# Multiplications of constants put into the waits of a four-layer decoder's TensorE program

## The chip, the cores and the metric

The kernel runs on one core of a Trainium2 chip. The metric is the device time of one execution in microseconds, the median of several runs. The profile is of one execution, recorded by the hardware profiler.

## The reference

A decoder of four layers works on `x` of 8 sequences, 112 rows and 256 columns, all float32. Each layer is a self attention, a cross attention to a context of 375 rows and 192 columns, and a feed-forward part. After each of the twelve parts comes `x = layernorm(x + part(x))`. Cut to what matters here:

```python
# L0, L1 and L3 cross attention (16 heads of 16), L3 with an MLP behind it
q, k, v = x @ Wq + bq, ctx @ Wk + bk, ctx @ Wv + bv
out = softmax(clip_or_mask(q @ k.T) * scale) @ v
# L2 cross attention: rows of Q and K divided by their norms, then a second layernorm
K = K / maximum(sqrt(sum(K * K, -1)), 1e-12)
# L0 and L1 feed-forward: top 2 of 8 experts for each row, 256 -> 1024 -> 256
# L2 feed-forward: rows and weights rounded to int8, one product 256 x 256
# L3 feed-forward: gated layer and three layers of 1024 hidden columns
```

## The kernel before, in words

Each engine has its own instruction stream, written out by hand, and semaphores order the engines among each other. The twelve parts follow one another on one core. The set order of the TensorE stream is what matters around this change: an instruction that waits for a semaphore holds back all that stands behind it on the same engine.

The attentions are software pipelines over the 8 sequences (called batches `b`). `cross_steps` calls a `step` for each batch, and in the cross attentions for each of four groups `g` of four heads: `scores` (L1145) of the current group, `transposes` (L1158) and `values` (L1172) of groups two and three steps back, and between them the projections of the next batch (`q_in` L1118, `keys` L1126, `value_rows` L1132) and the end of an earlier one (`output_rows` L697, `output_columns` L703, `project_rows` L710, and `rows_t` L691, which turns the normalised rows). When there is no next batch the pipeline drains: steps 8 and 9 hold only the ends of batches 6 and 7. `hidden` (L1181) and the second product (L1190) belong to the MLP of the cross attention in L3.

The cross attention of L2 (`cross_normed`) has three steps a batch. Its `key_sums` (L1355) forms the squared norms of the keys: six matmuls of 128 x 125 with one column of ones, each recorded as two instructions. VectorE reads three columns of the result (`key_sums` of VectorE).

The expert layers (`experts`) begin with routing: `route_logits` (L1090), `route_ranks` (L1098 to L1101), transposes of the weights (L1473), the biases (L1479), and then for every tile of rows `turned` (L1490), `up` (L1501) and `down` (L1514), whose weights come by DMA. They end with `rows_t` of the 8 batches, which follow gathers on GpSimd. The quantised layer of L2 (`quantised`, L1549, L1556) runs over pairs of batches, with VectorE in front of each product and behind it.

A float32 matmul is recorded as two instructions, a transpose as one.

Of the kernel before, what the change touches and what calls it, by code (L numbers as in the profile page):

```python
# [22 lines left out]
ALU = mybir.AluOpType  # L23
# [189 lines left out]
def decoder(nc, ctxT, mask, x, consts, ffn_small, packs, ring_dram, moe_up, moe_dn, out):  # L213
    ctx = ExitStack()
    with ctx:
# [460 lines left out]
        def _(pe):  # L676
# [8 lines left out]

            def rows_t(sub, b, p, ps=TL):
# [60 lines left out]
            def diff(sub):  # L747
# [88 lines left out]
                def step(b, g, p, back, more, one, two):  # L836
# [4 lines left out]
                    if back[0]:  # L841
                        if two:
                            pe.wait_ge(ln_dve, START + 3 * ln_unit(sub, b - 2) + 1)
                        maxima(b)
                        scores_t(b, p)
                    if one:
                        if back[0]:
                            pe.wait_ge(anm_done, at(sub, "n1", b, 1))
                        else:
                            pe.wait_ge(ln_dve, START + 3 * ln_unit(sub, b - 2) + 1)  # L850
# [6 lines left out]
                    if two:  # L857
                        if not more:
                            pe.wait_ge(sv_done, at(sub, "s1", B - 1, 1))
                        rows_t(sub, b - 2, p, OT)  # L860
# [9 lines left out]
            def causal(sub):  # L870
# [17 lines left out]
                def step(b, g, p, back, more, one, two):  # L888
# [15 lines left out]
                    if two:  # L904
                        if more:
                            pe.wait_ge(sv_done, at(sub, "s1", b + 1, 1))
                        rows_t(sub, b - 2, p, bank[5])
# [5 lines left out]
            def rope(sub):  # L913
# [48 lines left out]
                def step(b, g, p, back, more, one, two):  # L962
# [23 lines left out]
                    if two:  # L986
                        rows_t(sub, b - 2, p, bank[5])
# [116 lines left out]
            def cross(sub):  # L1104
# [56 lines left out]

                def values(b, g, p):
# [41 lines left out]
                q_in(0, 0, bank[5])  # L1204

                def route(b, g):
# [10 lines left out]
                    bank0_reads += 1  # L1217

                def step(b, g, p, back, more, one, two):
# [4 lines left out]
                    if g == 0:  # L1224
# [13 lines left out]
                        elif two:  # L1238
                            project_out(b - 2)
                    if g == 1:  # L1240
# [7 lines left out]
                        if back[2]:  # L1248
                            transposes(*back[2], 1)
                        if back[0] and not sub.mlp:  # L1250
# [13 lines left out]
                    if g == 2:  # L1264
# [8 lines left out]
                        if back[2]:  # L1273
                            transposes(*back[2], 1)
                        if back[0]:
# [7 lines left out]
                        if two and not sub.mlp:  # L1283
                            if back[0]:
                                pe.wait_ge(cv_done, at(sub, "c3", b, 2))
# [5 lines left out]
                    if g == 3:  # L1291
# [8 lines left out]
                        if back[2]:  # L1300
                            transposes(*back[2], 1)
                        if back[0] and sub.mlp:
                            pe.wait_ge(cv_done, at(sub, "c3", b, 2))
                            value_rows(b, p, 2, TL)
                        if (one or two) and back[0]:
                            pe.wait_ge(cv_done, at(sub, "c3", b, 3))
                        if two and sub.mlp:
                            rows_t(sub, b - 2, p)
                        if one:
                            if two:  # L1310
# [6 lines left out]
                        if one:  # L1317
                            output_columns(sub, b - 1)
# [1987 lines left out]
```

## Time and profile before

| | us |
|---|---|
| median of 3 runs | 2008.54 |
| lowest and highest run | 1997.43, 2016.37 |
| the profiled execution, its own time | 1994.87 |
| its span, first to last instruction | 1993.0 |
| TensorE busy with matmuls | 1639.7 |
| VectorE, ScalarE, GpSimd busy | 935.7, 693.1, 426.8 |

The granted clock of TensorE is told as a share of its full speed of 2.4 GHz; the share of 0.50 is its lower level of 1.2 GHz. A mean of 0.89 over a stretch is a mixture of the two.

### The profile page before, as it was taken

How to read it: one execution, taken by the hardware profiler on the slowest of the kernel's cores; microseconds unless marked ns; L12 is line 12 of the kernel's file. 1: busy time of each engine (PE TensorE's matmuls, PEld its weight loads, DVE VectorE, ACT ScalarE, POOL GpSimd, SP SyncE). 2: the span in 40 equal slices, each digit the busy share in tenths (PEclk: the TensorE clock that was granted, in tenths of full speed). 3: DMA queues.
4: the chain of work that ended last, by engine and by line, in shares of the span. 5: the costliest groups of instructions: out<-in, count | busy, mean ns of one | idle time of the engine just before them, and what ended most of it. 6: DMA issues, size and time to landing. Idle time of an engine off the chain costs nothing.

```text
span 1993.0 us, 40139 instructions
## 1 busy us (share of the span) xinstructions
PE 1639.7 (82%) x14330; PEld 1303.4 (65%) x14330; DVE 935.7 (47%) x2522; ACT 693.1 (35%) x1618; POOL 426.8 (21%) x683
## 2 busy tenths in 40 slices
PE   7977887779965879897697689993697999889998
PEld 6865555569964656565596456662585667679887
DVE  3544565520114646666310551335444555655765
ACT  2325554313312335443122114450463544321110
POOL 1224564600015421111000433331121000000100
PEclk9989998869987989987699688886798998989999
DMA  8001000059950000000496100000001000013232
GB/s 355 1 1 39 13 12 6 29 218 325 320 196 24 1 26 22 15 7 11 179 325 242 35 28 13 18 7 31 1 1 49 13 12 6 23 43 106 85 122 67
DMA packets 38811, 150.87 MB, mean 76 GB/s; under 512 B 5760, under 2 KB 16640, under 8 KB 27136
## 3 DMA queue, kind: packets, MB, share of 16 engines
q1 hardware_dynamic: 36352, 143.33, 20.9%
q0 software_dynamic: 2304, 5.51, 0.9%
q8 instruction: 94, 1.54, 0.3%
q14 instruction: 61, 0.50, 0.1%
HBM read 129.02 MB, written 19.79 MB: 75 GB/s over the span
## 4 chain that ended last, share of the span: by engine, by line
PE 66%; DVE 11%; issue 9%; ACT 6%; DMA 4%; POOL 3%; DVEq 0%; SPq 0%; ACTq 0%; POOLq 0%
PE bank L1501 6%; PE bank L1514 5%; PE bank L1158 5%; PE bank L1145 4%; PE bank L1461 4%; PE bank L1462 4%; PE bank L1463 4%; PE bank L1172 3%; PE bank L710 3%; PE bank L1132 3%; ACT arena L1846 2%; PE bank L719 2%; DMA xrow<-slots 2%; PE bank L1374 1%; PE bank L697 1%
## 5 line engine op out<-in xcount | busy, mean ns | idle before, releaser
L1846 ACT ACTIVATE arena<-big,nm 112x375 f32<-112x375 f32 x384 | 218.7, 603 | 89.2 <-DVE big L2570 31.1
L1158 PEld LDWEIGHTS bank<-cst,arena 112*125 112x125 f32 x1152 | 161.8, 199 | 75.4 <-issue 45.0
L1158 PE MATMUL bank<-cst,arena 112*125 112x112 f32 x1152 | 183.9, 290 | 6.2 <-ACT big L1856 4.8
L2846 POOL TENSOR_TENSOR mv<-mv,cst 112x1 f32<-112x1 f32 x104 | 23.5, 226 | 693.3 <-DVE mv L2043 693.1
L691 PE MATMUL bank<-cst,xln 112*128 112x112 f32 x176 | 44.8, 347 | 140.8 <-DVE xln L2049 117.5
L1967 ACT ACTIVATE htile<-bank,wup 128x128 f32<-128x128 f32 x280 | 79.7, 368 | 178.2 <-PE bank L1501 178.2
L2579 DVE COPY big<-bank 125x448 f32<-125x448 f32 x160 | 96.4, 622 | 92.9 <-PE bank L1158 92.6
L1501 PE MATMUL bank<-xtile,wup 128*128 128x128 f32 x1120 | 134.0, 279 | 0.2
L691 PEld LDWEIGHTS bank<-cst,xln 112*128 112x128 f32 x176 | 22.5, 174 | 168.4 <-DVE xln L2049 116.5
L1501 PEld LDWEIGHTS bank<-xtile,wup 128*128 128x128 f32 x1120 | 131.0, 196 | 1.1 <-DVE xtile L2659 1.0
L1514 PE MATMUL bank<-wdn,htile 128*128 128x256 f32 x560 | 126.3, 379 | 0.0
L1657 ACT COPY xT<-bank 128x224 f32<-128x224 f32 (+1 forms) x96 | 33.3, 346 | 262.1 <-PE bank L691 256.3
L1856 ACT COPY big<-bank 125x448 f32<-125x448 f32 x128 | 67.5, 529 | 159.8 <-PE bank L1158 159.7
L2671 DVE COPY yrow<-bank 128x256 f32<-128x256 f32 x35 | 14.9, 425 | 221.4 <-PE bank L1514 221.4
L2570 DVE TENSOR_SCALAR_CACHE_REDUCE big<-bank 112x375 f32<-112x375 f32 x192 | 96.3, 544 | 36.5 <-PE bank L1145 32.7
L1132 PE MATMUL bank<-wat,ctxb 96*125 96x256 f32 x288 | 83.2, 414 | 36.5 <-ACT big L1831 29.0
L1514 PEld LDWEIGHTS bank<-wdn,htile 128*128 128x128 f32 x560 | 104.0, 190 | 12.7
L3003 POOL TENSOR_SCALAR arena<-arena,c_lo 112x375 f32<-112x375 f32 x64 | 98.0, 1544 | 61.9 <-ACT c_lo L1850 61.8
L1145 PE MATMUL bank<-big,arena 32*112 32x375 f32 x768 | 99.4, 555 | 9.2 <-POOL arena L2994 5.7
L2003 ACT ACTIVATE tmp<-bank,ffs 128x448 f32<-128x448 f32 x48 | 30.5, 636 | 183.2 <-PE bank L1463 183.2
L3119 POOL DMA_INDIRECT route<-slots,arena x24 | 23.5, 977 | 296.4 <-DMA slots<-yrow 290.9
L1132 PEld LDWEIGHTS bank<-wat,ctxb 96*125 96x125 f32 x288 | 51.0, 198 | 49.8 <-ACT big L1831 35.9
(343 smaller groups left out, 3564.5 us busy)
## 6 DMA issues: line engine op xcount, KB each, us to landing
wup<-in_moe_up SPq DMA_DIRECT2D x35, 1028.0 KB, 7.3
wdn<-in_moe_dn SPq DMA_DIRECT2D x35, 1024.0 KB, 6.2
vspace<-in_ring SPq DMA_DIRECT2D x40, 512.0 KB, 3.9
slots<-mlpw SPq DMA_DIRECT2D x11, 1024.0 KB, 25.3
ctxb<-in_ctxT SPq DMA_DIRECT2D x32, 281.2 KB, 3.0
xrow<-slots SPq DMA_DIRECT2D x35, 128.0 KB, 5.1
slots<-yrow SPq DMA_DIRECT2D x35, 128.0 KB, 7.1
wat<-in_pack SPq DMA_DIRECT2D x1, 2464.5 KB, 11.7
```

Of the source, the lines that this page charges most:

```text
L1132: mm = pe.matmul(out[0:KT, 0:DM], ctxb[:, p, k, t * KT:(t + 1) * KT], wv[:, k, :], start=(k == 0), stop=(k == 1))
L1145: pe.matmul(bank[j][0:T, 0:S2], c_qm[rows, p, g // 2, g % 2, :], c_kT[rows, p, g // 2, :], start=True, stop=True).then_inc(cs_ready, 1)
L1158: mm = pe.transpose(bank[4 + (3 * g + t) % 2][0:KT, j * T:(j + 1) * T], c_pr[:, g, j, t * KT:(t + 1) * KT], ident[0:T, 0:T])
L1461: pe.matmul(out, weights[0], rows[0], start=start, stop=False)
L1462: pe.matmul(out, weights[0], rows[1], start=False, stop=False)
L1463: return pe.matmul(out, weights[1], rows[0], start=False, stop=stop)
L1501: mm = pe.matmul(bank[2 + 2 * (g % 2) + m // 4][:, m % 4 * ROWS:(m % 4 + 1) * ROWS], wup[:, g % 3, k * HID + 128 * m:k * HID + 128 * m + 1 ...
L1514: mm = pe.matmul(bank[6 + g % 2][:, 0:DM], htile[:, g % 2, k, :], wdn[:, g % 3, k * DM:(k + 1) * DM], start=(k == 0), stop=(k == 7))
L1846: nc.scalar.activation(c_pr[:, g, j, :], c_sc[:, g % 2, j, :], ACT.Exp, bias=nm[:, p, h:h + 1], scale=-1.0).then_inc(cexp_done, 1)
L2570: ins = dve.tensor_scalar(c_sc[:, g % 2, j, :], bank[j][0:T, 0:S2], -CLAMP if sub.clip else LOWEST, CLAMP if sub.clip else -LOWEST, ALU.ma ...
L2579: dve.tensor_copy(c_pts[:, g % 2, t, :], bank[4 + (3 * g + t) % 2][0:KT, 0:4 * T]).then_inc(ct1_done, 1)
L3003: ins = nc.gpsimd.tensor_scalar(c_pr[:, g, j, :], c_pr[:, g, j, :], c_lo[:, p, h:h + 1], 1.0, ALU.max, ALU.min)
```

## The change

A new helper `warm(out, n)` issues one matmul of 128 x 128 constants (`rhsT`, a weight that is loaded at the start) with `n` columns of the same constants into a bank of PSUM that nothing reads before it is written again. Calls of it stand in front of TensorE instructions that wait for another engine:

- in the loops of the cross attentions of L0, L1 and L3 (`warm_turns`, which first waits until the bank's earlier contents were copied out): after `transposes(..., 1)` of groups 1, 2 and 3, 512 columns in L0 and 192 or 256 in L1 and L3, and 256 in front of `rows_t`;
- in their drains (`idle`), three at their openings, and in the drains of the self attentions of L0, L1 and L2;
- in the expert layers: in the routing, in front of the first tile of the second such layer, and in front of the last two `rows_t`;
- in the quantised layer, four in front of each of its two waits per pair.

Over the whole execution these are 32 calls with 512 columns, 157 with 256 and 31 with 192. Apart from it, `key_sums` multiplies by 64 columns of ones instead of one, and VectorE takes every 64th column of the result.

```diff
@@ new helper
+            def warm(out, n):
+
+                pe.wait_ge(ffn_small_in, 16)
+                pe.matmul(out[:, 0:n], f("rhsT")[:, 0:128], f("rhsT")[:, 0:n], start=True, stop=True)
...
@@ diff, step (causal and rope have 4 - 2 * one calls of 256 ahead of rows_t when not back[0])
+                        if not more:
+                            warm(bank[4], 512)
+                            warm(bank[4], 512)
                         maxima(b)
...
                         else:
+                            for _ in range(4):
+                                warm(bank[4], 512)
                             pe.wait_ge(ln_dve, START + 3 * ln_unit(sub, b - 2) + 1)
                         output_columns_d(b - 1)
...
                             pe.wait_ge(sv_done, at(sub, "s1", B - 1, 1))
+                            if not back[0]:
+                                warm(bank[4], 512)
+                            if not one:
+                                warm(bank[4], 512)
                         rows_t(sub, b - 2, p, OT)
...
@@ cross
+                def warm_turns(b, g, p, n):
+
+                    wait_tile(pe, sub, b, g, 0)
+                    warm(bank[4 + (3 * g + 2) % 2], n)
...
+                for _ in range(3):
+                    warm(bank[1], 256)
...
+                def idle(b, n):
+
+                    if isinstance(b, int) and b >= B:
+                        pe.wait_ge(cmax_ready, at(sub, "c16", B - 1, 16))
+                        for _ in range(n):
+                            warm(bank[3], 256)
...
@@ cross, step, g == 1
                             transposes(*back[2], 1)
+                        if back[0] and back[2] and not sub.mlp:
+                            warm_turns(*back[2], 512 if sub.clip else 192)
...
@@ cross, step, g == 2
                             transposes(*back[2], 1)
+                        if back[0] and back[2]:
+                            warm_turns(*back[2], 512 if sub.clip else 192)
...
                         if two and not sub.mlp:
+                            idle(b, 4)
                             if back[0]:
+                                warm_turns(*back[2], 256)
                                 pe.wait_ge(cv_done, at(sub, "c3", b, 2))
                             rows_t(sub, b - 2, p)
...
@@ cross, step, g == 3
+                        if back[0] and back[2] and sub.mlp:
+                            warm_turns(*back[2], 192)
+                        elif back[0] and back[2]:
+                            warm_turns(*back[2], 512 if sub.clip else 256)
                         if back[0] and sub.mlp:
                             pe.wait_ge(cv_done, at(sub, "c3", b, 2))
                             value_rows(b, p, 2, TL)
+                        if back[0] and back[2] and sub.mlp:
+                            warm_turns(*back[2], 256)
...
                         if two and sub.mlp:
+                            idle(b, 3)
                             rows_t(sub, b - 2, p)
                         if one:
+                            idle(b, 3 if not sub.mlp else 1)
...
@@ cross_normed, key_sums
-                            mm = pe.matmul(out[0:KT, t:t + 1], n_ksq[:, m, t * KT:(t + 1) * KT], c("ones")[:, 0:1],
+                            mm = pe.matmul(out[0:KT, 64 * t:64 * t + 64], n_ksq[:, m, t * KT:(t + 1) * KT], c("ones")[:, 0:64],
...
@@ experts
                 route_logits(n, 2, router)
+                for _ in range(8 if n else 4):
+                    warm(bank[3], 256)
                 route_ranks(n, 2)
 
+                for _ in range(0 if n else 10):
+                    warm(bank[3], 256)
...
                 pe.wait_ge(dn_done, db + B)
+                for _ in range(8 if n else 0):
+                    warm(bank[3], 256)
                 turned(0)
...
                 for t in range(B):
+                    if t >= B - 2:
+                        for _ in range(3):
+                            warm(bank[3], 256)
                     rows_t(sub, t, t % 2, bank[t % 2])
...
@@ quantised, the loop over pairs: four of 256 at its top, and
+                    for _ in range(4):
+                        warm(OT, 256)
                     for p in range(2):
                         rows_t(sub, b0 + p, p)
...
@@ VectorE, key_sums
-                    dve.tensor_scalar(n_rk[:, p, 0, :], bank[4][0:KT, 0:3], 1e-24, None, ALU.max).then_inc(nk_ready, 1)
+                    dve.tensor_scalar(n_rk[:, p, 0, :], bank[4][0:KT, 0:192].rearrange("p (t e) -> p t e", e=64)[:, :, 0], 1e-24, None, ALU.max).then_inc(nk_ready, 1)
```

In the loop of the cross attention of L0 the TensorE stream has, in the part of group 2 behind the scores, the turned scores (arena to bank4 and bank5), the keys and a row of the values (both to bank7), and `rows_t` (from xln). Before:

```order
L1158 MATMUL bank4<-cst,arena 125x112 x4
L1267 ISA
L1126 MATMUL bank7<-ctxb,wat1 128x375 x2
L514 REGISTER_ALU
L1158 MATMUL bank5<-cst,arena 125x112 x4
L1277 REGISTER_ALU
L1132 MATMUL bank7<-wat1,ctxb 125x256 x2
L1285 REGISTER_ALU
L688 REGISTER_ALU
L691 MATMUL bank7<-cst,xln 128x112 x2
```

And with the change, where the same lines have other numbers:

```order
L1176 MATMUL bank4<-cst,arena 125x112 x4
L1303 ISA
L1144 MATMUL bank7<-ctxb,wat1 128x375 x2
L514 REGISTER_ALU
L1176 MATMUL bank5<-cst,arena 125x112 x4
L512 REGISTER_ALU
L689 MATMUL bank4<-ffs 128x512
L1315 REGISTER_ALU
L1150 MATMUL bank7<-wat1,ctxb 125x256 x2
L689 MATMUL bank4<-ffs 128x256
L693 REGISTER_ALU
L696 MATMUL bank7<-cst,xln 128x112 x2
```

The constants (ffs) are multiplied ahead of the value rows, which wait for the keys' bank, and ahead of `rows_t`, which waits for the value rows' bank; nothing else changed its place.

In the drain of the same part and the routing behind it, TensorE had, from `rows_t` of batch 6 to the weights' transposes:

```order
L691 MATMUL bank7<-cst,xln 128x112 x2
L1172 MATMUL bank6<-big,vspace 32x112 x12
L1098 MATMUL bank0<-arena,cst 112x16
L1099 MATMUL bank0<-arena,cst 112x16
L697 MATMUL bank7<-cst,arena 112x128 x4
L703 MATMUL bank7<-cst,arena 128x112 x2
L710 MATMUL bank7<-wat1,big 112x256 x2
L691 MATMUL bank7<-cst,xln 128x112 x2
L1090 MATMUL bank0<-ffs,xT 112x8 x4
```

With the change, from the same `rows_t` on:

```order
L689 MATMUL bank3<-ffs 128x256 x4
L696 MATMUL bank7<-cst,xln 128x112 x2
L1195 MATMUL bank6<-big,vspace 32x112 x12
L1116 MATMUL bank0<-arena,cst 112x16
L1117 MATMUL bank0<-arena,cst 112x16
L689 MATMUL bank3<-ffs 128x256 x3
L702 MATMUL bank7<-cst,arena 112x128 x4
L689 MATMUL bank3<-ffs 128x256
L708 MATMUL bank7<-cst,arena 128x112 x2
L689 MATMUL bank3<-ffs 128x256
L715 MATMUL bank7<-wat1,big 112x256 x2
L689 MATMUL bank3<-ffs 128x256 x4
```

Every instruction that waits there has one to four multiplications of constants in front of it.

## Rows read from the trace of the kernel before

**Rows 1.** Cores: span, mean clock. Page: TensorE's busy time, its clock in 40 slices.

```profile
core 0: 1993.0 us, clock 0.890
...
PE 1639.7 (82%) x14330; PEld 1303.4 (65%) x14330; DVE 935.7 (47%) x2522; ACT 693.1 (35%) x1618; POOL 426.8 (21%) x683
...
PEclk9989998869987989987699688886798998989999
```

**Rows 2.** Busy times by stretch: length, busy (count) of each engine, then PEclk, DMA.

```profile
132.00:160.00 28.00, 18.74 (x74) 14.14 (x74) 7.51 (x23) 4.35 (x10) 4.74 (x9) 0.70 0.16 56
195.00:378.00 183.00, 147.28 (x1403) 105.61 (x1402) 111.81 (x285) 100.44 (x228) 101.76 (x94) 0.93 0.05 13
378.00:432.00 54.00, 31.34 (x194) 23.49 (x193) 20.69 (x85) 5.93 (x14) 13.39 (x17) 0.59 0.38 144
585.00:626.00 41.00, 10.82 (x38) 7.10 (x38) 19.30 (x49) 4.22 (x13) 26.04 (x42) 0.54 0.27 86
704.00:736.00 32.00, 22.39 (x151) 14.62 (x151) 11.09 (x35) 7.84 (x19) 6.92 (x15) 0.73 0.11 39
874.00:920.00 46.00, 38.81 (x298) 27.39 (x296) 29.29 (x115) 18.34 (x39) 3.90 (x8) 0.78 0.00 1
...
1181.00:1206.00 25.00, 17.10 (x63) 11.71 (x64) 7.19 (x19) 3.34 (x7) 6.99 (x14) 0.66 0.16 56
1211.00:1341.00 130.00, 126.57 (x1339) 90.54 (x1338) 39.67 (x116) 63.88 (x130) 44.66 (x80) 0.84 0.05 14
1350.00:1425.00 75.00, 26.55 (x96) 16.14 (x92) 42.37 (x146) 9.48 (x25) 15.30 (x40) 0.54 0.06 20
...
1635.00:1705.00 70.00, 63.94 (x529) 47.11 (x529) 36.92 (x111) 31.61 (x72) 6.87 (x14) 0.83 0.03 9
1736.00:1763.00 27.00, 17.69 (x84) 13.79 (x83) 9.73 (x23) 3.93 (x9) 2.27 (x6) 0.68 0.12 39
```

**Rows 3.** Timeline of TensorE in L2's cross attention: start, length, what, idle before.

```profile
1222.77 2.51 PE L1388 MATMUL bank<-arena,vspace 125*32 125x112 f32 x96
...
1231.26 1.39 PE L1355 MATMUL bank<-cst,big 128*125 128x1 f32 x12
...
1240.22 2.51 PE L1388 MATMUL bank<-arena,vspace 125*32 125x112 f32 x96
...
1259.87 2.51 PE L1388 MATMUL bank<-arena,vspace 125*32 125x112 f32 x96
```

**Rows 4.** Timeline of TensorE: matmuls of 512, 256 and 64 columns.

```profile
122.39 1.88 PE L771 MATMUL bank<-wat,xTb 128*112 128x512 f32 x4
...
1179.80 1.12 PE L710 MATMUL bank<-wat,big 128*112 128x256 f32 x4 [0.55 <-DVE big L2075]
...
1185.27 2.05 PE L710 MATMUL bank<-wat,big 128*112 128x256 f32 x4 [0.56 <-DVE big L2075]
...
1497.78 1.91 PE L1033 MATMUL bank<-vspace,arena 112*128 112x64 f32 x16
```

**Rows 5.** Timeline of TensorE in the loop of L0's cross attention.

```profile
252.99 1.13 PE L1132 MATMUL bank<-wat,ctxb 96*125 96x256 f32 x4 [1.40 <-ACT big L1831]
...
260.64 0.65 PE L697 MATMUL bank<-cst,arena 128*112 128x128 f32 x4 [1.59 <-ACT vspace L1837]
```

**Rows 6.** Timeline of TensorE in the loop of L3's cross attention.

```profile
1611.05 0.38 PE L691 MATMUL bank<-cst,xln 112*128 112x112 f32 x2 [0.65 <-ACT vspace L1837]
...
1638.19 0.41 PE L691 MATMUL bank<-cst,xln 112*128 112x112 f32 x2 [0.63 <-ACT vspace L1837]
...
1668.86 0.39 PE L691 MATMUL bank<-cst,xln 112*128 112x112 f32 x2 [0.65 <-ACT vspace L1837]
```

**Rows 7.** Timeline of TensorE: waits in a drain, an expert layer's end, the quantised layer.

```profile
145.17 0.98 PE L820 MATMUL bank<-cst,big 112*128 112x112 f32 x4 [4.56 <-DVE big L2130]
...
618.99 0.64 PE L691 MATMUL bank<-cst,xln 112*128 112x112 f32 x2 [0.60 <-DVE xln L2049]
...
1387.87 1.01 PE L1549 MATMUL bank<-cst,scratch 112*128 112x112 f32 x4 [2.84 <-DVE scratch L2727]
```

More of the change, by code:

```diff
@@ L906, in step @@
                             pe.wait_ge(sv_done, at(sub, "s1", b + 1, 1))
+                        for _ in range(0 if back[0] else 4 - 2 * one):
+                            warm(bank[4], 256)
                         rows_t(sub, b - 2, p, bank[5])
@@ L986, in step @@
                     if two:
+                        for _ in range(0 if back[0] else 4 - 2 * one):
+                            warm(bank[4], 256)
                         rows_t(sub, b - 2, p, bank[5])
@@ L1238, in step @@
                         elif two:
+                            if not one:
+                                idle(b, 1)
                             project_out(b - 2)
@@ L1317, in step @@
                         if one:
+                            idle(b, 1)
                             output_columns(sub, b - 1)
@@ L1557, in quantised @@
                         mm.then_inc(dn_ready, 1)
+                    for _ in range(4):
+                        warm(OT, 256)
                     for p in range(2):
```

## The prediction

> **What bounds the kernel now.** I read the line of the core and the page's top lines first [rows 1]: TensorE is busy for 1639.7 of 1993.0 us, nearly twice VectorE, and the line of its granted clock shows where it ran at less than full speed. The mean of the clock is 0.890; since a stretch at the lower level counts 0.50, about 2 x (1 - 0.89) x 1993 = 438 us passed at 1.2 GHz. The reader is to see that these tenths fall in the same places as the dips of work between the layers: the drains of the attentions, the expert layers' ends, the quantised layer, and, apart from them, one loop that is always busy.
>
> Next I read the busy times by stretch [rows 2], because a low clock costs only as much as TensorE had to do in it. Low time in a stretch is 2 x (1 - clock) x length; had it been at full clock, the busy part of it would have taken half. So the most that a stretch can give back is (1 - clock) x TensorE's busy time in it. That gives, in order of the rows: 5.6, 10.3, 12.8, 5.0, 6.0, 8.5, 5.8, 20.3, 12.2, 10.9 and 5.7 us. The third and the fourth (the end of L0's cross attention with the expert layer's opening, and the end of the expert layer) occur a second time a layer later with much the same look, so together about 121 us. The whole of that is a ceiling: it holds only where TensorE is what the rest waits for.
>
> The row of 1211 to 1341 us stands out. TensorE is busy in 126.57 of 130 us and yet its clock is 0.84, so something that TensorE does there lets it fall. The timeline of that loop [rows 3] shows one candidate: `key_sums`, whose 12 records multiply one column each and take 1.39 us, in the stretch where consecutive batches begin 17.45 and 19.65 us apart. Last I read single waits [rows 5 to 7], to see what the added work has to fit in.
>
> **The change, part by part: prices.** A multiplication of constants is one float32 matmul, two records. Two matmuls of 512 columns took 1.88 us at full clock, so 0.94 for one; two of 256 took 1.12 us at full clock and 2.05 at the lower one [rows 4], so 0.56 and 1.03; 192 columns I put at three quarters, 0.42. All 220 calls are then 32 x 0.94 + 157 x 0.56 + 31 x 0.42 = 131 us of TensorE, at most, since a weight load in front is in these rows too. They can't be free by number, only by lying in waits.
>
> **Key sums.** Removed: nothing. Added: 63 columns in each product. L1033, with 64 columns, took 1.91 us for 16 records, 0.12 us each [rows 4]; L1355 with one column 1.39 / 12 = 0.12 [rows 3]. So the price is nil at these sizes, and VectorE reads the same three numbers with a stride. What it may give is the 20.3 us of the loop. Ends: 0 and 20; I take 18, near the upper end, since no other line of the loop multiplies single columns, and TensorE is 97% busy there, so that half of the low time is lost in full.
>
> **Loops of the cross attentions.** In L0 a batch has three calls of 512 and one of 256; ahead of the value rows TensorE waited 1.40 us, ahead of the output rows 1.59 us [rows 5], and 0.94 us fits in either. In L1 and L3 the calls are 192 and 256 wide, 0.42 and 0.56, against waits such as 0.65, 0.63 and 0.65 ahead of `rows_t` [rows 6]: it fits, by a tenth. Their cost is hidden by ScalarE's copies; without that cover, four calls a batch would cost some 2 us. The gain: L3's batches are 27.1 us apart where the first pair of rows stands and 30.7 in the second [rows 6], and the clock over the second is 0.83 [rows 2]. Two and a bit such batches at 3.5 us each are 8, of a ceiling of 10.9. In L0 the ceiling is 10.3, and a part of it is hidden, because TensorE waits for ScalarE anyway [rows 5]; I take 4.5. With these waits used, ScalarE's copies remain what is late next.
>
> **Drains, openings and routing.** Each set of calls stands in front of an instruction that waits, as in the 4.56 us ahead of L820 [rows 7], where four of 512 columns take 3.8 us. What stands behind is the drain's own chain of short products, which TensorE shares with VectorE and ScalarE; only its own links get shorter, and a link can be doubled by the clock, as the L710 pair of 1.12 and 2.05 us shows [rows 4]. So I take around half to two thirds of each ceiling: 4 for the drain at 132 us, 3 each at 704 and 1181, 4 at the end of L1's cross attention (874), 3 at 1736, and 3 each (of 12.8) for the two drains with routing, where the expert's opening waits for DMA [rows 2]. Together 23. Ends: -10, if the calls overrun, and 46.
>
> **Expert layers' ends.** Three calls of 256, 1.7 us, stand ahead of each of the last two `rows_t`, where one waited only 0.60 us [rows 7]. They can delay it by 1.1 us, twice in each of two layers, 4 us; against that, the next layer opens at the higher clock, ceiling 5.0 a layer [rows 2]. I put it at 0, with ends of +4 and -10.
>
> **The quantised layer.** Four calls take 2.24 us, in waits like the 2.84 us ahead of L1549 [rows 7]. VectorE is in front of and behind each product, and TensorE is busy in only 26.55 of 75 us, so half of the 12.2 ceiling: 6. Ends 0 and 12.
>
> By the Trainium skill, page "TensorE: Matmul & The Clock Gate", section Terms, the loss to the gate is the throttled time times the share of the clock that is withheld. By that rule the kernel would have 438 x 0.5 = 219 us to win, and an added multiplication would be worth more than it is here. The normed loop's row agrees with it (97% busy); the quantised layer's does not (35% busy), so the sum keeps to the busy times.
>
> **Sum.** 18 + 8 + 4.5 + 23 + 0 + 6 = 59.5 us off the profiled execution's own 1994.87, so 1935. That execution lies 13.7 us below the median of the runs, 0.7%, and within their spread; allowing a little for that, I say 1938.
>
> **Rivals.**
> *A: the drains do not hold.* Their waits are too broken up, the clock falls again before the links that matter, and sets of four that still run at the lower level take 4 x 1.03 = 4.1 us where 2.84 were free: 1.3 us in each of 8 waits of the quantised layer, 10 us. Only the loops gain, 30.5. Time 1974. For it: the lowest clocks, 0.54 to 0.59, stand where TensorE is least busy [rows 2]. Against it: sets of three and four are longer than any other stretch of work there.
>
> *B: the key sums are not why the clock falls in the normed loop.* Then 18 us are missing: 1953. For it: they are 1.39 us in 17.45, a small part of a batch. Against it: no other line of the loop multiplies single columns.
>
> *C: the falls only move* to other batches, half of the loops' 30.5 us is kept, and the drains give back 5 in overruns: 1985. For it: one batch of the same loop is slow and the next is not [rows 3, 6], so a fall needs little. Beside it stands the Trainium skill, page "TensorE: Matmul & The Clock Gate", Part 1, which puts the ramp's cost under 1% of a typical kernel's span. By that the change could give 20 us at best, which is about this rival's time; the rows have low time in over a fifth of the span [rows 1].
>
> *D: slower. The clock does not answer to multiplied constants.* Then every call in a wait is taken at the lower level where that is the level today, and overruns: 1.88 against 1.40 us in L0 (0.48 x 3 calls x 7 batches = 10), 1.03 against 0.65 in L1 and L3 (0.38 x 4 x 7 x 2 = 21) and the 10 of the quantised layer, with no gain: +41, so 2036. It decides if the granted clock of the stretches of [rows 2] stays where it is although the waits are full. For it: nothing in this trace multiplies for no purpose. Against it: an unread product is the same work for TensorE.
>
> **Chances.** Forecast 0.60, A 0.18, B 0.08, C 0.09, D 0.05. A difference of 1% of 2008.54, 20 us, is about what a measurement of this kernel can tell from no change, so faster means under 1988. The forecast's own range is 1906 (the ceilings at some three quarters, 89 us) to 1962 (the normed loop and half of the rest lost to overruns). To leave out no more than 2 in 10 the range goes on to A with a margin, 1982; C, D and a part of the tails stay outside. Faster: the forecast, A, B and about half of C, which lies at the border, 0.87 with the tails taken off; same 0.09; slower 0.04.
>
> **What would show it.** Key sums: clock near 1.0 in the row of the normed loop, and all its batches at about 16 us. Loops: L3's batches at 27 us throughout, the waits ahead of L1132, L697 and `rows_t` filled but these instructions no later within the batch. Drains: L710 at 1.12 us, not 2.05, in every drain, and clocks of 0.9 in the rows at 132, 704, 1181 and 1736. Experts: the last two `rows_t` late by 1 us or not. Quantised: the pairs closer together than before. Mean clock about 0.95 or more.
>
> The prediction is wrong if the clock rises and the time does not, which would say that TensorE is not what these stretches wait for; or if the clock stays low beside the filled waits; or if waits that were 1.4 us long in one batch are much shorter in others, so that the calls push every batch back.

## The result, and the profile after

The changed kernel took 1948.79 us (median of 10 runs, 1945.23 to 1953.00), the kernel before 2005.51 us (median of 10, 1995.01 to 2016.37). The ratio is 0.972, with a 95% interval from 0.969 to 0.974: 2.8% or 57 us faster. The forecast was 1938 us, 11 us below what came, in a range from 1906 to 1982.

The line of the core and the page's lines of the profiled execution after (span and mean granted clock; busy time, share and instructions of each engine; clock in 40 slices):

```profile
core 0: 1945.5 us, clock 0.939
...
PE 1701.1 (87%) x14770; PEld 1343.4 (69%) x14770; DVE 935.6 (48%) x2522; ACT 692.5 (36%) x1618; POOL 426.5 (22%) x683
...
PEclk9999998879996989999799799996997999999999
```

Against [rows 1] TensorE is busy 61 us longer, 1701.1 against 1639.7 us, and yet the span is 47.5 us shorter. The mean clock went from 0.890 to 0.939: time at 1.2 GHz fell from 438 to 2 x (1 - 0.939) x 1945.5 = 237 us.

Busy times by stretch of the changed kernel, for the places of [rows 2] in the same order (length, busy time and count of PE, PEld, DVE, ACT, POOL, then clock, DMA share, GB/s):

```profile
133.00:159.00 26.00, 22.65 (x98) 15.05 (x97) 7.51 (x23) 3.94 (x9) 5.25 (x10) 0.87 0.18 62
192.00:374.00 182.00, 162.36 (x1424) 109.51 (x1426) 110.89 (x282) 99.78 (x226) 98.92 (x91) 0.94 0.05 13
374.00:429.00 55.00, 44.21 (x284) 34.34 (x280) 21.95 (x89) 7.10 (x17) 16.37 (x20) 0.78 0.38 146
588.00:622.00 34.00, 12.87 (x51) 8.62 (x52) 19.98 (x51) 4.11 (x13) 20.87 (x37) 0.60 0.14 41
699.00:728.00 29.00, 24.28 (x168) 16.67 (x169) 11.36 (x37) 7.45 (x18) 6.42 (x15) 0.82 0.13 44
870.00:907.00 37.00, 31.08 (x274) 21.84 (x275) 25.08 (x101) 15.97 (x33) 2.10 (x6) 0.91 0.01 2
1168.00:1191.00 23.00, 18.32 (x95) 12.44 (x94) 6.89 (x19) 6.39 (x13) 8.33 (x15) 0.92 0.17 61
1196.00:1305.00 109.00, 104.63 (x1305) 75.59 (x1304) 39.71 (x116) 59.89 (x122) 42.79 (x77) 1.00 0.06 17
1314.00:1392.00 78.00, 46.67 (x245) 33.15 (x245) 42.90 (x147) 13.14 (x31) 15.30 (x40) 0.76 0.06 20
1600.00:1662.00 62.00, 58.64 (x552) 42.84 (x551) 36.74 (x111) 32.04 (x73) 6.87 (x14) 1.00 0.04 10
1693.00:1717.00 24.00, 18.29 (x106) 14.42 (x105) 10.50 (x24) 4.33 (x9) 2.27 (x6) 0.93 0.13 44
```

The reader is to compare the clock column. The normed loop stands at 1.00 (0.84 before) and L3's loop at 1.00 (0.83). The drains of the five rows at 133, 699, 870, 1168 and 1693 us rose to 0.82 to 0.93 from 0.66 to 0.78, the drain with routing (374) only to 0.78 from 0.59, the expert layer's end (588) to 0.60 from 0.54. L0's loop, in the second row, only went from 0.93 to 0.94, and the quantised layer went from 0.54 to 0.76 while its stretch stayed almost as long.

Where the time went can be read to some tenths of a microsecond, because VectorE issues the same 2522 instructions in both kernels: the same instruction is looked up in both traces, and what a stretch gained or lost is the difference between its first and last. The columns of e1 and so on are other kernels, told below, against the same execution of before:

| stretch of before, us | place | after | after again (e11) | key sums alone (e1) | one column (e4) |
|---|---|---|---|---|---|
| 132 to 226 | L0: drain, cross opening, first batch | -5.3 | -2.8 | +3.8 | +5.7 |
| 226 to 376 | L0: cross loop | +3.2 | -0.9 | +4.1 | +4.0 |
| 376 to 432 | L0: drain, routing | -1.5 | -3.0 | -1.1 | -1.3 |
| 704 to 736 | L1: self attention's drain | -3.3 | -5.6 | 0.0 | +1.7 |
| 736 to 874 | L1: cross loop | +2.8 | +1.4 | +0.5 | +1.6 |
| 874 to 985 | L1: cross end, routing | -7.5 | -7.7 | +2.5 | +2.0 |
| 1085 to 1211 | L1: experts' end, L2: drain | -6.5 | -4.7 | -3.0 | -1.8 |
| 1211 to 1341 | L2: normed loop | -16.6 | -17.0 | -16.5 | -16.9 |
| 1350 to 1425 | quantised layer | -2.1 | -2.2 | -0.1 | 0.0 |
| 1500 to 1525 | L3: cross opening | +3.2 | -0.5 | +2.6 | +2.5 |
| 1633 to 1705 | L3: cross loop | -8.4 | -8.4 | -4.0 | -3.9 |
| 1736 to 1763 | L3: cross drain | -4.2 | -4.3 | 0.0 | -1.0 |

The first and the second column of numbers are the same program. Where they differ, as in L0's loop (+3.2 and -0.9), the two executions of one program had their falls at different places (the clock over that loop is 0.93 in the one and 0.97 in the other); where they agree within half a microsecond (the normed loop, L3's loop and drain, the quantised layer), the change did it. The stretches left out come to some -1.5 in the changed kernel. In the row from 1085 to 1211 e1 and e4, without effective calls there, are shorter than before too, by 3.0 and 1.8, so not all of the 6.5 and 4.7 is the calls'.

The timeline of TensorE in the normed loop (start, length, line, shape):

```profile
1202.23 2.51 PE L1437 MATMUL bank<-arena,vspace 125*32 125x112 f32 x96
...
1210.71 1.43 PE L1404 MATMUL bank<-cst,big 128*125 128x64 f32 x12
...
1218.52 2.51 PE L1437 MATMUL bank<-arena,vspace 125*32 125x112 f32 x96
...
1235.38 2.51 PE L1437 MATMUL bank<-arena,vspace 125*32 125x112 f32 x96
```

Batches are now 16.3 and 16.9 us apart, against 17.45 and 19.65 in [rows 3], and the 12 records of 64 columns take 1.43 us where 12 of one column took 1.39. L3's loop has the same evenness:

```profile
1576.17 0.38 PE L696 MATMUL bank<-cst,xln 112*128 112x112 f32 x2 [0.21 <-ACT vspace L1899]
...
1603.31 0.41 PE L696 MATMUL bank<-cst,xln 112*128 112x112 f32 x2 [0.20 <-ACT vspace L1899]
...
1630.06 0.38 PE L696 MATMUL bank<-cst,xln 112*128 112x112 f32 x2 [0.21 <-ACT vspace L1899]
```

The distances are 27.1 and 26.8 us, and the waits of 0.65 us of [rows 6] are 0.2 us long, filled to that by the call ahead.

### The profile page after: what moved, and what is told of

It reads as the page before. It is cut to its first block, busy times and chain, and to the rows that moved or that the text cites. A ratio compares the mean times of both kernels' runs of the same rounds, so it can differ in the third digit from the quotient of the medians.

```text
span 1945.5 us, 41123 instructions
## 1 busy us (share of the span) xinstructions
PE 1701.1 (87%) x14770; PEld 1343.4 (69%) x14770; DVE 935.6 (48%) x2522; ACT 692.5 (36%) x1618; POOL 426.5 (22%) x683
## 3 DMA queue, kind: packets, MB, share of 16 engines
q8 instruction: 97, 1.59, 0.3%
## 4 chain that ended last, share of the span: by engine, by line
PE 68%; DVE 11%; issue 8%; ACT 5%; POOL 4%; DMA 3%; SPq 1%; DVEq 0%; ACTq 0%; POOLq 0%
PE bank L1554 6%; PE bank L1567 6%; PE bank L1176 5%; PE bank L1163 4%; PE bank L1510 4%; PE bank L1511 4%; PE bank L1512 4%; PE bank L1195 3%; PE bank L715 3%; PE bank L1150 3%; PE bank L724 2%; PE bank L1144 2%; PE bank L689 2%; ACT arena L1908 2%; DMA xrow<-slots 1%
## 5 line engine op out<-in xcount | busy, mean ns | idle before, releaser
L1176 PEld LDWEIGHTS bank<-cst,arena 112*125 112x125 f32 x1152 | 156.8, 193 | 72.9 <-issue 41.7
L1176 PE MATMUL bank<-cst,arena 112*125 112x112 f32 x1152 | 178.8, 284 | 6.3 <-ACT big L1918 3.8
L689 PE MATMUL bank<-ffs 128*128 128x256 f32 (+2 forms) x440 | 147.8, 461 | 3.0 <-ACT big L1918 1.2
L696 PE MATMUL bank<-cst,xln 112*128 112x112 f32 x176 | 39.9, 314 | 97.6 <-DVE xln L2111 87.5
L689 PEld LDWEIGHTS bank<-ffs 128*128 128x128 f32 x440 | 89.4, 222 | 19.3 <-issue 5.2
L1163 PE MATMUL bank<-big,arena 32*112 32x375 f32 x768 | 96.1, 528 | 5.8 <-POOL arena L3056 1.8
L1150 PE MATMUL bank<-wat,ctxb 96*125 96x256 f32 x288 | 79.2, 398 | 16.1 <-ACT big L1893 11.1
```

Source lines behind the costliest of these rows:

```text
L689: pe.matmul(out[:, 0:n], f("rhsT")[:, 0:128], f("rhsT")[:, 0:n], start=True, stop=True)
L1150: mm = pe.matmul(out[0:KT, 0:DM], ctxb[:, p, k, t * KT:(t + 1) * KT], wv[:, k, :], start=(k == 0), stop=(k == 1))
L1163: pe.matmul(bank[j][0:T, 0:S2], c_qm[rows, p, g // 2, g % 2, :], c_kT[rows, p, g // 2, :], start=True, stop=True).then_inc(cs_ready, 1)
L1176: mm = pe.transpose(bank[4 + (3 * g + t) % 2][0:KT, j * T:(j + 1) * T], c_pr[:, g, j, t * KT:(t + 1) * KT], ident[0:T, 0:T])
```

## The experiments

Each was timed in five rounds beside the kernel before; medians are told, and the difference to the changed kernel's 1948.8, which a second set of runs repeated (e11). The kernel before had medians of 2006.28 us beside e1 to e4, 2003.62 beside e5 to e8 and 2003.73 beside e9 to e12, so a difference of some 2 us between sets says little.

**e1: the key sums alone.** In the kernel before, with VectorE's stride as in the change:

```diff
-  mm = pe.matmul(out[0:KT, t:t + 1], n_ksq[...], c("ones")[:, 0:1], ...)
+  mm = pe.matmul(out[0:KT, 64 * t:64 * t + 64], n_ksq[...], c("ones")[:, 0:64], ...)
```

> The kernel before with the 64 columns of the key sums as its only change. Theory (the key sums let the clock fall in the normed loop, and that loop is all TensorE): the stretch of 130 us gets about 16.6 us shorter, as it did between the two traces, its clock goes from 0.84 to about 1.0, and the kernel takes about 1989 us against 2005.5. Rival (the loop gained because the multiplications of constants ahead of it left the clock high): no change, about 2005, and the clock of that stretch stays near 0.84.

Measured: 1987.11 us, ratio 0.992 (0.988 to 0.996), 19 us below the 2006.28 of the kernel before. The stretch of the normed loop, by the busy times by stretch, has a row that answers to the 1211 row of [rows 2]:

```profile
1223.00:1332.00 109.00, 104.82 (x1304) 75.63 (x1302) 39.96 (x116) 59.93 (x122) 42.49 (x77) 1.00 0.06 17
```

Its clock is 1.00. The window is narrower than that of [rows 2]; by matched instructions the loop is 16.5 us shorter. The rival falls: nothing stands ahead of this loop that wasn't there before, and the whole gain of the loop came with the wider products.

**e4: every call cut to one column.** In the changed kernel, with the wide key sums kept:

```diff
 def warm(out, n):
+    n = 1
```

> The changed kernel with every multiplication of constants cut to one column: the same instructions, weight loads and waits in the same places, hardly any columns; the key sums keep their 64. Theory (the gain outside the normed loop is the clock's, and it answers to what TensorE multiplies): most of it is lost, mean clock about 0.90, and the time is near that of the key sums alone, 1985 to 1992 us. Rival (the gain comes with the instructions themselves, as weights loaded earlier or a queue that is kept filled): near the changed kernel, 1945 to 1955 us.

Measured: 1989.42 us, ratio 0.992 (0.988 to 0.995), so the time of the key sums alone. The line of the core:

```profile
core 0: 1991.4 us, clock 0.890
```

The clock is at 0.890, as in the kernel before (e1, with the same key sums, has 0.896). The 220 calls are still there, with their weight loads and waits; so neither they nor a fuller queue gave the gain, and they cost next to nothing either (2 us against e1, within the interval). What is multiplied in them lifts the clock, and with the clock goes the time.

**e5: the loops and the key sums alone.** The changed kernel without the calls in drains, openings, routing, expert layers and the quantised layer (each `for _ in range(...)` of them set to 0, and `idle` empty).

> The changed kernel with the 64 columns of the key sums and the multiplications in the loops of the cross attentions alone; those in drains, openings, routing, expert layers and the quantised layer are left out. Theory (the drains gave some 26 us by the two traces, the quantised layer 2, the expert layers' ends 2): about 1976 to 1980 us. Rival (much of the drains' gain is the loops', which hand over a high clock): 1960 to 1968.

Measured: 1976.11 us, ratio 0.989 (0.984 to 0.993), 27.3 us above the changed kernel. Two of its drains, those of L0's and L1's self attention, in the busy times by stretch:

```profile
134.00:164.00 30.00, 19.61 (x72) 14.06 (x72) 7.60 (x23) 3.94 (x9) 5.27 (x10) 0.67 0.15 54
708.00:740.00 32.00, 22.09 (x148) 14.12 (x147) 11.00 (x36) 8.34 (x20) 6.94 (x15) 0.73 0.11 40
```

Their clocks, 0.67 and 0.73, are those of [rows 2] (0.70, 0.73). These two follow loops that hold no calls in any kernel. The rival is met more directly in L3's cross attention, whose loop keeps its calls; its loop and its drain in e5:

```profile
1616.00:1680.00 64.00, 60.62 (x568) 44.16 (x563) 38.58 (x116) 32.37 (x73) 7.64 (x16) 1.00 0.03 10
1711.00:1738.00 27.00, 17.84 (x88) 14.03 (x87) 10.45 (x24) 4.34 (x9) 2.28 (x6) 0.68 0.11 39
```

The loop stands at 1.00 and the drain is back at 0.68, as in [rows 2], 0.8 us shorter than before by matched instructions instead of 4.2. So these drains have to keep their own clock. It isn't so everywhere: from 874 to 932 us, the end of L1's cross attention, e5 is 4.6 us shorter than before, the changed kernel 2.9 and e1 1.9 longer. There the calls of the loop go on in the batches written out behind it, and in this trace they alone give the gain.

**e3: without L3's loop.**

```diff
 def warm_turns(b, g, p, n):
+    if sub.mlp:
+        return
```

> The changed kernel without the multiplications in the loop of L3's cross attention. Theory (two or three of its batches ran at 1.2 GHz and stretched from 27 to 31 us): the 8 us come back, 1957 us, with low clock in the last batches. Rival (the falls there came from where the chip's clock happened to be when the loop began, and the drains ahead of it cured that): under 2 us, 1949 to 1951.

Measured: 1956.16 us, ratio 0.974 (0.970 to 0.978), 7.4 us above the changed kernel. The timeline at `rows_t` of three batches:

```profile
1573.37 0.38 PE L696 MATMUL bank<-cst,xln 112*128 112x112 f32 x2 [0.65 <-ACT vspace L1901]
...
1604.02 0.41 PE L696 MATMUL bank<-cst,xln 112*128 112x112 f32 x2 [0.66 <-ACT vspace L1901]
...
1634.69 0.38 PE L696 MATMUL bank<-cst,xln 112*128 112x112 f32 x2 [0.65 <-ACT vspace L1901]
```

Two batches of 30.7 us in a row, each with the wait of 0.65 us back, where the changed kernel has 27. The theory's 8 us came back within the uncertainty.

**e2: without the loops of L0 and L1** (the same edit with `if not sub.mlp`).

> The changed kernel without the multiplications in the loops of L0's and L1's cross attentions; drains, openings, L3's loop and the rest stay. Theory (these calls fit in waits of batches whose clock does not fall anyway, and cannot cover the longer waits of the first unrolled batch): no gain is lost, 1943 to 1949 us against 1948.8, since the two loops together were 6.0 us longer in the changed kernel's trace than before. Rival (the forecast's term: the loop of L0 is worth 4.5 us, and without it the falls come back in more batches): 1953 us or more.

Measured: 1952.70 us, 3.9 us above the changed kernel, but with a ratio of 0.972 (0.968 to 0.976) that can't be told from it. The median lies just short of the rival's 1953, and the interval decides for neither. In the traces of e1, e2, e4 and of the kernel before, which lack these calls or have them with one column, L0's loop differs by +4.1, +5.1, +4.0 and 0; in those of after, e3, e5, e6, e7, e11 and e12, which have them, by +3.2, +3.0, +1.6, +0.9, +3.3, -0.9 and +4.5. Between the two means, 3.3 and 2.2, that is about 1 us gained, and it shows that the execution which the forecast was read from was the best of the four. What e2's trace lacks stands in two other places, where these calls are made too: from 132 to 226 us (L0's first batch) it is 0.8 us longer than before, and the traces of after, e3, e6, e7, e11 and e12 are 1.7 to 5.4 shorter; from 736 to 985 us, in L1, it is 0.6 shorter, and they are 4.7 to 6.3. But that is one trace, of the slowest of e2's six executions, so it points at these places and doesn't show them. What the calls in these two loops are worth, between 0 and some 5 us, stays open.

**e6: without the quantised layer's calls.**

> The changed kernel without the eight multiplications in each pair of the quantised layer. Theory (VectorE sets the pace there, and the two traces differ by 2.1 us in that stretch): 1950 to 1952 us. Rival (the forecast's term of 6 us): 1955.

Measured: 1950.91 us, ratio 0.975 (0.971 to 0.979), 2.1 us above. Its stretch and, of the changed kernel, the products that open a pair:

```profile
1314.00:1394.00 80.00, 30.68 (x216) 20.16 (x209) 42.38 (x146) 12.76 (x30) 16.10 (x42) 0.57 0.06 19
```
```profile
1341.02 1.00 PE L1609 MATMUL bank<-cst,scratch 112*128 112x112 f32 x4 [0.36 <-DVE scratch L2789]
...
1351.64 0.62 PE L1609 MATMUL bank<-cst,scratch 112*128 112x112 f32 x4 [1.27 <-DVE scratch L2789]
...
1361.79 1.00 PE L1609 MATMUL bank<-cst,scratch 112*128 112x112 f32 x4 [0.21 <-DVE scratch L2789]
```

Without the calls the clock is at 0.57, near the 0.54 of [rows 2]. With them, the pairs still follow one another by 10.6 and 10.2 us, against 10.6 in the kernel before (from 1387.87 to 1398.50), with VectorE named ahead of each: the clock rose and the pace did not.

**e12: without the three calls ahead of the last two `rows_t`** of the expert layers.

> The changed kernel without the three calls ahead of each of the last two transposes of rows at the end of the expert layers. Theory (the forecast's term: what they delay and what the next layer's start gains cancel): within 2 us of the changed kernel. Rival (the next self attention then opens at 1.2 GHz as it did before): 2 to 5 us slower.

Measured: 1949.93 us, ratio 0.972 (0.969 to 0.976), 1.1 us above: no difference that can be measured, as the theory had it.

**e11: the changed kernel again.**

> The changed kernel once more, unchanged, beside the others on one chip, as the level that they are compared with: 1948 to 1949 us, as in its first ten runs.

Measured: 1948.79 us, ratio 0.972 (0.968 to 0.976).

Three runs then followed what the changed kernel left. In L0's loop its clock still fell in every trace behind the loop's full-speed batches. The timeline of TensorE there:

```profile
308.30 0.65 PE L702 MATMUL bank<-cst,arena 128*112 128x128 f32 x4 [0.72 <-ACT vspace L1899]
...
316.01 1.65 PE L1108 MATMUL bank<-ffs,xT 128*112 128x8 f32 x16
...
318.26 1.61 PE L1163 MATMUL bank<-big,arena 32*112 32x375 f32 x8 [0.60 <-DVEq L2437]
...
333.92 1.13 PE L1150 MATMUL bank<-wat,ctxb 96*125 96x256 f32 x4 [2.28 <-ACT big L1893]
...
344.70 0.65 PE L702 MATMUL bank<-cst,arena 128*112 128x128 f32 x4 [2.58 <-ACT vspace L1899]
```

Output rows (L702) are 26.8 us apart in the batches ahead, and 36.4 us here (344.70 - 308.30); in the kernel before the same distance was 35.5. In the other traces with the changed kernel's calls and logits in L0 (e3, e5, e6, e7, e11, e12) it is between 32.7 and 36.5, so a single trace tells little here. This is the first batch written out behind the loop. TensorE multiplies the routing logits, 16 records of 8 columns (L1108), and then waits; the scores behind (L1163) take 1.61 us for 8 records that take 0.90 at full clock. Further on it waits 2.28 and 2.58 us with a call already made.

**e7: more calls in drains.** Calls of 256 columns in the drains of L3's self attention (2, 4 and 1) and of L2's cross attention (5, 7, 1 and 1), and 4 ahead of the quantised layer's first wait:

```diff
+  for _ in range(2 if back[0] else 4):        # linear, when not more
+      warm(bank[4], 256)
   rows_t(sub, b - 2, p)
...
+  for _ in range(0 if back[0] else 5 if one else 7):   # cross_normed
+      warm(bank[4], 256)
   rows_t(sub, b - 2, p)
```

> The changed kernel with more multiplications of constants of 256 columns where its trace still has low clock behind waits: the drain of L3's self attention (two and four ahead of its last transposes of rows, one ahead of the output columns), the drain of L2's cross attention (five and seven, and one ahead of rows and columns), and four ahead of the quantised layer's first wait. Theory (these stretches, 24 and 27 us at 1.2 GHz, are chains with products of TensorE in them): 4 to 6 us faster than the changed kernel, 1943 to 1945. Rival (VectorE's and GpSimd's links set these chains, or the calls overrun): 1948 to 1951.

Measured: 1945.77 us, ratio 0.973 (0.968 to 0.977), 3.0 us below the changed kernel, which the interval doesn't set apart from it. By matched instructions the opening behind L3's self attention took 3.6 us less than before (after: 3.2 more, e11: 0.5 less), but the stretch of 1350 to 1425 us gained nothing by it (-1.2 against -2.1).

**e9 and e10: the two cures of that batch, one by one.** e9 widens the logits, e10 puts a second call into the two long waits:

```diff
-  pe.matmul(bank[0][0:T, 8 * t:8 * t + 8], xT[...], f(router)[:, 8 * k:8 * k + 8], ...)     # e9
+  pe.matmul(bank[0][0:T, 8 * t:8 * t + 64], xT[...],
+            ffs[:, FFN_AT[router][0] + 8 * k:FFN_AT[router][0] + 8 * k + 64], ...)
...
   warm_turns(*back[2], 512 if sub.clip else 192)                                            # e10
+  if isinstance(b, int) and b == B - 2 and not sub.mlp:
+      warm_turns(*back[2], 512 if sub.clip else 256)
...                                                        # and the same behind the call of group 3
```

> The changed kernel with the routing logits of L0 and L1 at 64 columns instead of 8 as its only addition. Theory (the 16 records of 8 columns, 1.65 us behind a wait, are what lets the clock fall at the first unrolled batch of the two loops): the stretch from the loop's start to its end in L0, which was 3.2 us longer than before in the changed kernel, gets 5 to 7 us shorter; 1941 to 1945 us in all. Rival (the second calls in that batch's long waits gave the gain of the kernel with all additions): 1947 to 1950.

> The changed kernel with a second call in the long waits of the first unrolled batch of L0's and L1's cross attentions as its only addition. Theory (the clock has fallen ahead of these waits, at the routing logits, so that calls run there at 1.2 GHz): within 2 us of the changed kernel, 1946 to 1950. Rival (they keep the clock up from there on): 1941 to 1945.

Measured: e9 1943.47 us, ratio 0.968 (0.964 to 0.972); e10 1942.45 us, ratio 0.968 (0.965 to 0.972). Each is some 5 to 6 us below the changed kernel. The intervals of the ratios overlap with e11's (0.968 to 0.976), but all 12 executions are under 1945.5 and four of e11's six above 1948. The theory of e9 held in its total, that of e10 fell: the second calls help as much by themselves. Timelines of e9, then of e10:

```profile
313.08 0.65 PE L702 MATMUL bank<-cst,arena 128*112 128x128 f32 x4 [0.72 <-ACT vspace L1899]
...
320.79 1.70 PE L1108 MATMUL bank<-ffs,xT 128*112 128x64 f32 x16
...
336.30 1.53 PE L1150 MATMUL bank<-wat,ctxb 96*125 96x256 f32 x4 [2.28 <-ACT big L1893]
...
347.48 1.10 PE L702 MATMUL bank<-cst,arena 128*112 128x128 f32 x4 [3.04 <-ACT vspace L1899]
```
```profile
311.84 0.65 PE L702 MATMUL bank<-cst,arena 128*112 128x128 f32 x4 [0.72 <-ACT vspace L1903]
...
319.55 1.65 PE L1108 MATMUL bank<-ffs,xT 128*112 128x8 f32 x16
...
335.84 1.13 PE L1150 MATMUL bank<-wat,ctxb 96*125 96x256 f32 x4 [1.42 <-ACT big L1897]
...
345.36 0.65 PE L702 MATMUL bank<-cst,arena 128*112 128x128 f32 x4 [1.82 <-ACT vspace L1903]
```

The batch takes 34.4 us in e9 and 33.5 in e10. With wide logits alone the waits of 2.28 and 3.04 us still bring the clock down behind them (L702 takes 1.10 us instead of 0.65); with second calls alone it falls at the logits but not in the waits. The place that e9's theory named isn't shown: its trace has L0's loop 3.8 us shorter than the changed kernel's, not 5 to 7, and no shorter than that of e11. The same batch of L1 speaks for the wide logits: its output rows are 27.8 us apart in e8 and e9, which have them, and 29.0 to 30.7 in the eight other traces with these calls.

**e8: all of it**, e7 with e9 and e10.

> The kernel of the run before it in this list, with two things more: the routing logits multiply 64 columns instead of 8 (those beside the router's own, whose results are written over), and the first batch behind the loop in the cross attentions of L0 and L1, where the waits are 2.3 to 2.6 us long even with one call in them, has a second call ahead of the value rows and of the output rows. Theory (in the changed kernel's trace the clock falls right behind the 16 records of 8 columns, and again in these waits): 5 us or more below the kernel with more drains alone, about 1938. Rival (the batch is late for its engines' instructions, not for the clock, and calls at 1.2 GHz overrun): no faster than it.

Measured: 1939.70 us, ratio 0.970 (0.966 to 0.974), the fastest median of all: 9.1 us below the changed kernel and 6.1 below e7, with runs from 1937.25 to 1941.75. Alone, e7, e9 and e10 gave 3.0, 5.3 and 6.3, together 14.6, so they cure the same falls in part. Its timeline in the same batch:

```profile
310.65 0.65 PE L702 MATMUL bank<-cst,arena 128*112 128x128 f32 x4 [0.72 <-ACT vspace L1915]
...
318.36 1.69 PE L1113 MATMUL bank<-ffs,xT 128*112 128x64 f32 x16
...
320.66 0.90 PE L1168 MATMUL bank<-big,arena 32*112 32x375 f32 x8 [0.60 <-DVEq L2453]
...
333.88 1.13 PE L1155 MATMUL bank<-wat,ctxb 96*125 96x256 f32 x4 [1.42 <-ACT big L1909]
...
343.40 0.65 PE L702 MATMUL bank<-cst,arena 128*112 128x128 f32 x4 [1.83 <-ACT vspace L1915]
```

The logits' 16 records take 1.69 us with 64 columns against 1.65 with 8, the scores behind them 0.90 us, and the batch 32.8. It is still 6 us longer than the loop's own. At the waits of 1.42 and 1.83 us that are left ScalarE's copies are named as the releaser, and TensorE is at full clock, so the rest isn't the clock's.

## Why the forecast came out as it did

**The level.** The sum, 59.5 us, was taken off the profiled execution's 1994.87 us with 3 us allowed for the median. That step failed. Executions of the kernel before lie between 1986 and 2017 us, with medians of 2004 to 2006 in the four sets of runs, and the one profiled was in the lower part of them: the comparison at e2 shows it luckier in L0's loop than three others that had no calls there, or calls of one column. Against the median of 2005.5 the sum would have given 1946; 1948.8 was measured, a gain of 56.7. The forecast had named the 13.7 us and treated them as spread; they were most of its miss: 8 us of 10.8 came from the level, 2.8 from the sum.

**The terms**, forecast beside what the runs show:

| term | forecast | measured | by |
|---|---|---|---|
| key sums | 18 | 17 in the trace, 19 in medians | e1 |
| L3's loop | 8 | 7.4 (8.4 in the trace) | e3 |
| L0's loop (L1's none) | 4.5 | 0 to 5, median 3.9 | e2 |
| drains, openings, routing | 23 | 24 (27.3 less 2.1 and 1.1) | e5, e6, e12 |
| expert layers' ends | 0 | 1.1, not measurable | e12 |
| quantised layer | 6 | 2.1 | e6 |

Together 57.5 by the medians, against the 56.7 of the whole. The **quantised layer** was mis-sized: half of the ceiling was taken although VectorE is named ahead of the products, and only what TensorE does between VectorE's links could get shorter. **L0's loop** was reasoned from waits of 1.40 to 1.59 us, which are those of the loop's regular batches [rows 5]; there the calls fit, as forecast, and the waits are now 0.5 to 0.8 us. But the clock fell in the first batch behind the loop, whose waits are twice as long and whose logits are narrow, and the calls as placed don't prevent that. The sum gave L1's loop nothing, and e2's trace points at L1 and at L0's first batch, so that 3.9 comes near 4.5 doesn't say that the place was right.

**The drains** were right as a sum and uneven by place: L3's came to 4.2 of a ceiling of 5.7, L1's self attention between 3.3 and 5.6, and the two drains with routing, taken at 3 each, at 1.5 to 3.0 and 4.7. The end of L1's cross attention, taken at 4, came to 2.9, and by e5's trace it is the loop's calls that give it, so it seems to have stood in the wrong group. Two of the signs named came short: the mean clock is 0.939 and not 0.95, and the drains at 133 and 699 us have 0.87 and 0.82. That L710 (now L715) would be 1.12 us in every drain holds for most and not for all. In L2's self attention the next-to-last batch still shows the fall:

```profile
1164.12 1.52 PE L715 MATMUL bank<-wat,big 128*112 128x256 f32 x4 [0.55 <-DVE big L2137]
...
1169.98 1.12 PE L715 MATMUL bank<-wat,big 128*112 128x256 f32 x4 [0.56 <-DVE big L2137]
```

**The expert layers' ends** did what was forecast, but once a layer and not twice. Of before, then of the changed kernel, the last `rows_t` and the products behind it:

```profile
614.79 0.64 PE L691 MATMUL bank<-cst,xln 112*128 112x112 f32 x2 [3.04 <-DVE xln L2049]
...
620.26 3.73 PE L719 MATMUL bank<-xT,wat 128*128 128x112 f32 x16 [0.64 <-ACT xT L1657]
```
```profile
610.59 0.64 PE L696 MATMUL bank<-cst,xln 112*128 112x112 f32 x2 [3.04 <-DVE xln L2111]
...
615.87 0.36 PE L696 MATMUL bank<-cst,xln 112*128 112x112 f32 x2
...
616.86 2.01 PE L724 MATMUL bank<-xT,wat 128*128 128x112 f32 x16 [0.63 <-ACT xT L1719]
```

From the first of these rows to the last `rows_t` it was 4.2 us before (618.99 in [rows 7]) and is 5.3 now, 1.1 later; the next layer's 16 products behind it then take 2.01 us instead of 3.73.

**The rivals.** B falls by e1, D by e4, where the clock stayed low exactly because almost nothing was multiplied. A falls by e5: the drains are two fifths of the gain. C is right in one place, L0's loop, where the falls only moved, and wrong in L3's.

**The ceiling.** Of 201 us less at 1.2 GHz between the two profiled executions the time got back 47.5, a quarter. By the Trainium skill, page "TensorE: Matmul & The Clock Gate", section Terms, half of it, an estimate of 100 us, would have been expected. The measurement decides. In the normed loop the rule came near: 2 x 0.16 x 130 = 42 us of low time by [rows 2], half is 21, and 16.6 came back. The quantised layer's rows show why the whole gave less, since there the clock rose by 0.22 for 2 us. The same page of the Trainium skill, Part 1, has the ramp at under 1% of a typical kernel's span. Rival C read that as a bound on the change, which it is not: the page speaks there of the warm-up of a kernel's first matmuls, while here the clock is below nine tenths in 20 of the 40 slices of [rows 1], and 2.8% came back.

## What to carry to other kernels

Look for stretches whose granted clock is low, but price each by its TensorE busy time there and by who is named as the releaser: where TensorE is busy throughout, as in the normed loop, most of the clock's loss comes back (16.6 of at most 20.3 us), where another engine sets the pace, as in the quantised layer, little of it does (2.1 of 12.2). Products that are a few columns wide inside a busy loop can be the cause by themselves, and widening them to 64 columns cost 0.04 us in each of two places. Take the level of a forecast from the median of many executions and only the mechanism from one profile, above all when the clock's falls differ from execution to execution.

## What the runs showed of the hardware

Products of 1 and of 64 columns cost the same here (1.39 and 1.43 us for 12 records; 8 and 64 columns, 1.65 and 1.69 us for 16), and only the clock around them differed. The 220 calls of one column left the mean clock at 0.890, near the level without them (0.896 in e1), where calls of 192 to 512 columns in the same places had 0.939. The spread of the executions got smaller too: 26 us between the extremes of the kernel before (17 runs beside e1), 8 for the changed kernel's first ten and 12 for its six of e11, 4.5 for the six of e8. That the clock's falls make the spread fits with this and isn't shown by itself.
